# A four-layer graph network on one core: the second feed-forward product goes row tile by row tile, and small degree operations move

**Profiler page.** How to read it: one execution, slowest core, us unless ns; L and a number is a source line. 1 busy time by engine, 2 the same in 40 slices (tenths; PEclk the granted TensorE clock), 3 DMA queues, 4 the chain that set the end, 5 groups by cost and what they waited for, 6 DMA issues and landing times.

```text
span 470.3 us, 5919 instructions
## 1 busy us (share of the span) xinstructions
PE 450.2 (96%) x2096; PEld 326.7 (69%) x2096; DVE 310.4 (66%) x569; ACT 191.0 (41%) x266; POOL 150.0 (32%) x101
## 2 busy tenths in 40 slices
PE   8999999989899999799999999999999999999996
PEld 3456544434358888578778788888888888888765
DVE  5999868999997998953865836252263237134864
ACT  5898834537123440352632262133303332227230
POOL 4000033212112954454243444044434444344100
PEclk9999999989999999999999999999999999999999
DMA  8770007500000656145020222223221332020002
GB/s 275 160 294 1 1 2 168 101 0 0 1 1 1 149 144 200 24 79 191 1 64 27 91 89 91 89 89 113 90 91 32 115 144 77 14 89 1 0 1 89
DMA packets 24058, 37.48 MB, mean 80 GB/s; under 512 B 5728, under 2 KB 5984, under 8 KB 24032
## 3 DMA queue, kind: packets, MB, share of 16 engines
q1 hardware_dynamic: 21584, 32.80, 20.7%
q0 software_dynamic: 2160, 4.19, 5.2%
q10 hardware_dynamic: 288, 0.13, 0.1%
HBM read 36.07 MB, written 1.05 MB: 79 GB/s over the span
## 4 chain that ended last, share of the span: by engine, by line
PE 72%; DVE 16%; issue 5%; ACT 3%; POOL 2%; DVEq 1%; DMA 1%; POOLq 0%
PE ps L1240 16%; PE ps L1242 15%; PE ps L1241 15%; PE ps L1302 4%; PE ps L1313 4%; PE ps L1269 3%; PE ps L1268 3%; PE ps L1390 2%; DVE stats L762 2%; PE ps L1295 2%; DVE rsum L955 2%; DVE e_sb L395 1%; DVE one_src L836 1%; PE ps L1386 1%; PE ps L1412 1%
## 5 line engine op out<-in xcount | busy, mean ns | idle before, releaser
L473 POOL TENSOR_TENSOR w_lo<-w_stage,w_hi 128x1024 fp32r<-128x1024 f32 x21 | 51.6, 2456 | 136.4 <-ACT w_hi L559 125.7
L559 ACT ACTIVATE w_hi<-w_stage 128x2048 fp32r<-128x2048 f32 x22 | 42.0, 1909 | 53.4 <-PE ps L1242 53.4
L474 POOL TENSOR_TENSOR w_lo<-w_stage,w_hi 128x1024 fp32r<-128x1024 f32 x21 | 55.2, 2628 | 0.0
L1240 PE MATMUL ps<-w_hi,hid_hi 128*128 128x512 f32 x128 | 49.9, 390 | 0.5 <-DVE hid_lo L1151 0.5
L1242 PE MATMUL ps<-w_hi,hid_lo 128*128 128x512 f32 x128 | 49.8, 389 | 0.0
L1241 PE MATMUL ps<-w_lo,hid_hi 128*128 128x512 f32 x128 | 49.8, 389 | 0.0
L1240 PE MATMUL ps<-T_hi,w_hi 128*128 128x512 f32 (+1 forms) x112 | 41.0, 366 | 0.4 <-POOL w_lo L474 0.4
L1241 PE MATMUL ps<-T_lo,w_hi 128*128 128x512 f32 (+1 forms) x112 | 40.2, 359 | 0.0
L1242 PE MATMUL ps<-T_hi,w_lo 128*128 128x512 f32 (+1 forms) x112 | 40.2, 359 | 0.0
L1149 DVE TENSOR_SCALAR tmp<-ps,bl 128x512 f32<-128x512 f32 x16 | 12.0, 750 | 39.9 <-ACT hid_hi L713 39.9
L497 POOL TENSOR_TENSOR rstd<-vareps,scalars 128x1 f32<-128x1 f32 x24 | 15.9, 664 | 62.6 <-DVE vareps L764 62.6
(11 more groups left out here) (227 smaller groups left out, 984.4 us busy)
## 6 DMA issues: line engine op xcount, KB each, us to landing
w_stage<-in_L_gnn_Wr SPq DMA_DIRECT2D x8, 1024.0 KB, 5.3
w_stage<-in_L_gnn_Wl SPq DMA_DIRECT2D x8, 1024.0 KB, 5.0
w_stage<-in_L_gnn_W SPq DMA_DIRECT2D x5, 1024.0 KB, 5.7
x_sb<-in_x SPq DMA_DIRECT2D x4, 256.0 KB, 3.7
w_q<-in_L_gnn_Wq SPq DMA_DIRECT2D x1, 1024.0 KB, 7.8
w_k<-in_L_gnn_Wk SPq DMA_DIRECT2D x1, 1024.0 KB, 10.1
w_v<-in_L_gnn_Wv SPq DMA_DIRECT2D x1, 1024.0 KB, 5.7
w_o<-in_L_gnn_Wo SPq DMA_DIRECT2D x1, 1024.0 KB, 11.2
```

Source lines behind the costliest of these rows:

```text
L473: gp.tensor_tensor(w_lo[h][:, 0:2], stage[s][:, 0:2], f32(w_hi[h][:, 0:2]), ALU.subtract)
L474: gp.tensor_tensor(w_lo[h][:, 2:4], stage[s][:, 2:4], f32(w_hi[h][:, 2:4]), ALU.subtract)\
L559: nc.scalar.activation(w_hi[home(u)][:], stage[u % 2][:], ACT.Copy).then_inc(hi_made, 1)
L1240: nc.tensor.matmul(goal, a_hi, b_hi, start=start, stop=False, **kw)
```

**Starting point.**

| | before |
|---|---|
| median of 3 runs | 472.1 us (471.57 to 472.28) |
| the profiled execution | 472.32 us, span 470.3 us |
| TensorE (PE) busy | 450.2 us, 96% |
| VectorE (DVE) busy | 310.4 us, 66% |
| ScalarE (ACT) busy | 191.0 us, 41% |
| GpSimd (POOL) busy | 150.0 us, 32% |
| PE busy from 168.0 to 189.4 us (W2) | 21.40 of 21.40 us |
| PE busy from 189.4 to 209.5 us (small groups, beta) | 16.12 of 20.10 us |

**Reference program.**

```python
# layer 0, behind the attention
h1 = _layer_norm(x + attn_out, g1, be1)
ff = jax.nn.relu(h1 @ W1 + b1) @ W2 + b2          # W1 512x1024, W2 1024x512
x = x + _layer_norm(h1 + ff, g2, be2)
# layer 1
h = jnp.maximum(_layernorm(x), 0.0)
alpha = h @ wc
beta = h @ wn
sums = segment_sum(beta[dst], src)                # over edges
counts = segment_sum(ones, src)                   # degree of each node
x = x + alpha + sums / counts[:, None] + bias
```

**Change tried.** The second product is done row tile by row tile: the W2A half and the W2B half of tile 0, then both of tile 1, and so on, with the transposes of finished row tiles between. So both halves are split early. W2A goes to a third place (home 2, earlier used for WN) and its high part is made during the attention; W2B goes to home 0 and its high part is made before the activation of hidden tile 6; WN goes to home 1 and WC to home 2. The transposed low parts move into the row chains on VectorE, the order of the layer norms on GpSimd changes, the tiny degree operations move behind the last row chain, and the two small groups of matmuls move to banks 4 and 5, ahead of the last beta tile. GpSimd adds the b2 row before it makes the low part of W1B.

```diff
     hid_lo = place("hid_lo", [P, DT, N], F32R, rVZ + 3 * MAT)
-    w_hi.append(place("wn_hi", [P, 4, D], F32R, rVZ + 2 * MAT))
-    w_lo.append(place("wn_lo", [P, 4, D], F32R, rVZ + 3 * MAT))
+    w_hi.append(place("w_hi2", [P, 4, D], F32R, rVZ + 2 * MAT))
+    w_lo.append(place("w_lo2", [P, 4, D], F32R, rVZ + 3 * MAT))
     R4_hi = place("R4_hi", [P, NT, D], F32R, rVZ + 2 * MAT)
...
     ln_order = [(LN0, t) for t in range(NT)] + [(LN1, t) for t in range(NT)]
-    ln_order += [(LN2, 0)] + [x for t in range(1, NT) for x in ((LN2, t), (LN3, t - 1))] + [(LN3, NT - 1)]
+    ln_order += [(k, t) for t in range(NT) for k in (LN2, LN3)]
     ln_order += [(k, t) for k in (LN4, LN5) for t in range(NT)]
...
                 return first
-            if u == WN:
-                return pv_done, 2 * STEPS
-            return w_spent[u - 4] if u == WN + 2 else w_spent[u - 2]
+            if u == W2A:
+                return pv_done, 2 * (STEPS - 2)
+            return w_spent[u - 3] if u <= FIRST_EXPERT + 1 else w_spent[u - 2]
+        def hi_no(u):
+            return {W1B: 3, W2A: 2}.get(u, u + 1)
         def home(u):
-            return 2 if u == WN else u % 2
+            return {W2A: 2, W2B: 0, WN: 1, WC: 2}.get(u, u % 2)
...
             def split_lo(u):
-                gp.wait_ge(hi_made, u + 1)
+                gp.wait_ge(hi_made, hi_no(u))
                 gp.wait_ge(*w_free(u, (wo_done, NT)))
...
                 if k == 0:
-                    gp.wait_ge(hi_made, u + 1)
-                s = u % 2
-                ins = gp.tensor_tensor(w_lo[s][:, k], stage[s][:, k], f32(w_hi[s][:, k]), ALU.subtract)
+                    gp.wait_ge(hi_made, hi_no(u))
+                s, h = u % 2, home(u)
+                ins = gp.tensor_tensor(w_lo[h][:, k], stage[s][:, k], f32(w_hi[h][:, k]), ALU.subtract)
                 if k == DT - 1:
...
             gp.wait_ge(h_ready, NT)
+            gp.wait_ge(tr_done, tr_no(T1, NT - 1))
+            add_row("L0_gnn_b2", h_sb, b2_added)
             split_lo(W1B)
...
             gp.tensor_tensor(isd[:], deg_1[:], half_neg.to_broadcast([P, NT]), ALU.pow).then_inc(pow_made, 1)
-            gp.wait_ge(tr_done, tr_no(T1, NT - 1))
-            add_row("L0_gnn_b2", h_sb, b2_added)
             split_lo(W2A)
             split_lo(W2B)
-            split_lo(WN)
+            gp.wait_ge(*w_free(WN, None))
+            for k in range(DT):
+                split_lo_tile(WN, k)
             for k, t in ln_order[2 * NT:4 * NT]:
...
                     add_bias1(t - 1)
-            add_bias1(NT - 1)
+            gp.wait_ge(ln_out, ln_out_no(LN3, NT - 1))
             split_lo(WC)
+            add_bias1(NT - 1)
             split_lo(FIRST_EXPERT)
...
                     coarse_scores(i + 2, 0)
+            split_hi(W2A)
             attended_out(1)
...
             for j in range(FT):
-                if j == DT:
-                    split_hi(W2A)
+                if j == FT - 2:
+                    split_hi(W2B)
                 act.wait_ge(ff_done, j + 1)
...
                   .then_inc(ff_hi_made, 1)
-            split_hi(W2B)
             split_hi(WN)
-            for t in range(NT):
-                normalise(LN3, t, h_sb, x_sb, ACT.Relu)
-                if t == 0:
-                    act.wait_ge(reach_done, 1)
-                    nc.scalar.activation(reach_2[:], ps[:, 7, 0:2 * NT].rearrange("p (t w) -> p t w", t=NT), ACT.Copy)\
-                      .then_inc(reach_out, 1)
-                    act.wait_ge(deg_done, 1)
-                    nc.scalar.activation(inv_in_row[:], ps[:, 6, :], ACT.Copy).then_inc(deg_made, 1)
-                transposed_hi(T3, 4, t)
-                if t == NT - 2:
-                    split_hi(WC)
+            normalise(LN3, 0, h_sb, x_sb, ACT.Relu)
+            transposed_hi(T3, 4, 0)
+            normalise(LN3, 1, h_sb, x_sb, ACT.Relu)
+            transposed_hi(T3, 4, 1)
+            split_hi(WC)
+            normalise(LN3, 2, h_sb, x_sb, ACT.Relu)
+            transposed_hi(T3, 4, 2)
+            normalise(LN3, 3, h_sb, x_sb, ACT.Relu)
+            transposed_hi(T3, 4, 3)
+            act.wait_ge(reach_done, 1)
+            nc.scalar.activation(reach_2[:], ps[:, 4, 0:2 * NT].rearrange("p (t w) -> p t w", t=NT), ACT.Copy)\
+              .then_inc(reach_out, 1)
+            act.wait_ge(deg_done, 1)
+            nc.scalar.activation(inv_in_row[:], ps[:, 5, :], ACT.Copy).then_inc(deg_made, 1)
             for t in range(NT):
...
-            link(nc.vector.reciprocal(no_edge_nan[:], out_deg[:]))
-            link(nc.vector.tensor_scalar(no_edge_nan[:], no_edge_nan[:], 0.0, None, ALU.mult))
-            link(nc.vector.tensor_scalar(out_deg[:], out_deg[:], 1.0, None, ALU.max))
-            link(nc.vector.reciprocal(inv_out[:], out_deg[:]))
-            v.wait_ge(pow_made, 1)
-            link(nc.vector.tensor_copy(isd_2[:, :, 0], isd[:]))
-            nc.vector.tensor_tensor(isd_2[:, :, 1], isd[:], f32(isd_2[:, :, 0]), ALU.subtract).then_inc(isd_split, 1)
             v.wait_ge(ff_lo_made, FT)
-            for t in range(NT):
-                nc.vector.tensor_scalar(tmp[:, t, 0:P], ident[:], inv_in[:, t:t + 1], None, ALU.mult)\
-                  .then_inc(diag_made, 1)
+            def degree_columns():
+                link(nc.vector.reciprocal(no_edge_nan[:], out_deg[:]))
+                link(nc.vector.tensor_scalar(no_edge_nan[:], no_edge_nan[:], 0.0, None, ALU.mult))
+                link(nc.vector.tensor_scalar(out_deg[:], out_deg[:], 1.0, None, ALU.max))
+                nc.vector.reciprocal(inv_out[:], out_deg[:])
+                v.wait_ge(pow_made, 1)
+                link(nc.vector.tensor_copy(isd_2[:, :, 0], isd[:]))
+                nc.vector.tensor_tensor(isd_2[:, :, 1], isd[:], f32(isd_2[:, :, 0]), ALU.subtract)\
+                  .then_inc(isd_split, 1)
+                for t in range(NT):
+                    nc.vector.tensor_scalar(tmp[:, t, 0:P], ident[:], inv_in[:, t:t + 1], None, ALU.mult)\
+                      .then_inc(diag_made, 1)
             g2_row = wait_row(GAMMA2)
+            def x1_start(t):
+                n = ln_no(LN2, t)
+                link(nc.vector.scalar_tensor_tensor(h_sb[:, t, :], h_sb[:, t, :], moments[:, n - 1, 0:1], g2_row[:],
+                                                    ALU.subtract, ALU.mult))
             def x1_finish(t):
+                n = ln_no(LN2, t)
                 v.wait_ge(be2_added, 16)
-                link(norm_scaled(LN2, t, g2_row, x_sb[:, t, :], x_sb[:, t, :]))
+                v.wait_ge(ln_rstd, n)
+                link(nc.vector.scalar_tensor_tensor(x_sb[:, t, :], h_sb[:, t, :], rstd[:, n - 1:n], x_sb[:, t, :],
+                                                    ALU.mult, ALU.add))
                 norm_stats(LN3, t, x_sb)
-            for t in range(NT):
+            def y_in(t):
                 v.wait_ge(w2_done, t + 1)
...
                 ins.then_inc(y2_read, 1)
-                if t >= 2:
-                    norm_shift(LN3, t - 2)
                 v.wait_ge(y2_read, t + 1)
                 norm_stats(LN2, t, h_sb)
-                if 1 <= t < NT - 1:
-                    x1_finish(t - 1)
-            transposed_lo(T3, 4, 0)
-            x1_finish(NT - 2)
-            transposed_lo(T3, 4, 1)
-            norm_shift(LN3, NT - 2)
-            x1_finish(NT - 1)
-            transposed_lo(T3, 4, 2)
-            norm_shift(LN3, NT - 1)
-            transposed_lo(T3, 4, 3)
+            for t in range(NT):
+                y_in(t)
+                x1_start(t)
+                if t >= 2:
+                    transposed_lo(T3, 4, t - 2)
+                x1_finish(t)
+                if t == NT - 1:
+                    transposed_lo(T3, 4, NT - 2)
+                norm_shift(LN3, t)
+            degree_columns()
+            transposed_lo(T3, 4, NT - 1)
...
-            for half in range(2):
+            def w2_rows(t, half):
                 hi, lo = weights(W2A + half)
                 pe.wait_ge(ff_lo_made, DT * (half + 1))
-                for t in range(NT):
-                    for k in range(DT):
-                        f = half * DT + k
-                        last = mm3(ps[:, t, :], ff_hi[:, f, col(t)], ff_lo[:, f, col(t)], hi[:, k, :],
-                                   lo[:, k, :], f == 0, f == FT - 1)
-                    last.then_inc(w2_done if half else w2_half_done, 1)
-                if half == 0:
+                for k in range(DT):
+                    f = half * DT + k
+                    last = mm3(ps[:, t, :], ff_hi[:, f, col(t)], ff_lo[:, f, col(t)], hi[:, k, :], lo[:, k, :],
+                               f == 0, f == FT - 1)
+                last.then_inc(w2_done if half else w2_half_done, 1)
+            def row_transposes(t):
+                pe.wait_ge(ln_out, ln_out_no(LN3, t))
+                transposes(4 + t, t)
+            def beta_rows(t):
+                pe.wait_ge(tr_lo, split_no(T3, t))
+                pe.wait_ge(y2_read, t + 1)
```

(38 more changed lines are left out.)

**Outcome.** New time over old: 0.9967, so close to no change.

The changed kernel takes 470.25 us (median of 12 runs, 469.36 to 471.69) against 472.11 us before (12 runs). The ratio is 0.9967, 95% interval 0.9958 to 0.9977: a gain of about 0.3%. The profiled execution took 469.49 us, with a span of 467.7 us.

What follows compares the result with a forecast made beforehand. The prediction took TensorE to bound the kernel and summed 472.1 us before, plus a 2.6 us stall, minus a 1.5 us gain, to 473.2 us. Its range was 470.6 to 475.5 us, 8 in 10.

Steps and rivals of the forecast that it cites:

- the waits for normalised rows would vanish: Second layer, around the second product: TensorE idles 3.9 us in three waits; row-tile order gives chains twelve-product work to hide behind.
- the second half of row tile 0 would wait for the eighth low part of the hidden layer: Second product: all eight low parts needed 2.72 us after the hidden product; stall of 2.0 to 3.3 us, 2.6 in the middle.
- the 5.43 us of one low part in the old trace: Hidden layer: length of a low part ending behind GpSimd's work, against 0.69 us alone; one or two held up were forecast.
- the degree operations would be held up by GpSimd's work on WC: Ahead of the last transposed low part: they run when GpSimd starts WC's low part; about 1.9 us left for them.
- The 0.9 us set aside for a transposed low part: Part of the 4.3 us win left for a transposed low part that ends just behind the products ahead of it.
- the tail: Row chains and what follows: about 4.3 us won, less 0.9 us and about 1.9 us, leaving a gain of 1.5 us.
- the stall: TensorE's forecast wait for the last hidden low part, row tile 0, second half: 2.0 to 3.3 us, 2.6 in the middle.
- 4.3 us to be won: Stretch around the change: possible win from tile-by-tile order, before leaving 0.9 us and about 1.9 us of it.
- the wait for a weight's low part that it names beside them: TensorE in the stretch around the change: a few tenths idle for a low part of a weight, besides the 3.9 us.
- its likeliest case, a slower kernel: Whole kernel: slower by over 0.2%, chance 0.43, against 0.30 faster by over 0.2% and 0.27 within 0.2%.
- the two terms: The forecast's 2.6 us stall for low parts and its 1.5 us gain left from the waits for normalised rows.

**Why the prediction was wrong.**

The main cause of the gain is that TensorE no longer waits for the normalised rows of layer 1. Before, it stood idle for them three times, 3.9 us in all: the row tiles of the second product finished about 2.7 us apart, while the chain of two layer norms behind each keeps VectorE for some 5 us. Row tile by row tile, each chain runs beside the next tile's 5.4 us of products, and no such wait is left. With the old order, the old chains and the old places of the degree operations put back together, and the early splits kept, the 3.9 us returned and the kernel took 472.08 us, against 471.89 us for the kernel before in the same set of runs.

The order needs the second half of the change with it. With the row-tile order kept and only the tiny degree operations put back ahead of the first chain, that chain began 2.4 us later, TensorE waited 2.6 us for normalised rows and transposed low parts, and the kernel took 471.48 us. The stretch from the first matmul of the second product to the addition of the first alpha tile is 44.98 us before, 44.54 us in that run and 42.73 us in the changed kernel. Whether their new place alone would gain anything in the old order is not shown; with everything old put back they were done 4.7 us before VectorE began with the first finished row tile, and the 3.9 us were there all the same. Against the 3.9 us stand two new waits, 0.8 us and 0.9 us, so the stretch is 2.2 us shorter by the sum and 2.25 us by the profiles.

- That the waits for normalised rows would vanish was right.
- That the second half of row tile 0 would wait for the eighth low part of the hidden layer was right in kind and wrong in size: 2.0 to 3.3 us forecast, 2.6 us in the sum, 0.8 us measured. This is the step that failed. The forecast laid the 5.43 us of one low part in the old trace on the one or two low parts that run beside GpSimd's subtractions for W2B. They took 1.69 and 1.78 us. Each low part loses one hold-up and is done before the next tile comes, so there is no backlog.
- The one long low part of the old trace stood beside the subtractions for W2A, right behind the transfer that adds the b2 row. The diff moves that transfer ahead of the low part of W1B, and the forecast passed over the line. In the changed kernel the low part at this place takes 2.11 us. With the transfer put back alone it took 5.44 us again, TensorE waited 3.1 us, and the kernel took 475.48 us. That 3.1 us lies inside the forecast range by luck: the low parts beside the subtractions for W2B took 2.45 and 2.11 us there too, and it was the backlog behind the 5.44 us that reached TensorE.
- Why the place of the transfer matters is not shown. The spacing of GpSimd's two subtractions does not decide it: with the transfer just ahead they start 2.36 us apart (158.81 and 161.17) and VectorE's operation waits for both, but in the same run the next two start 2.35 us apart (164.96 and 167.31) and VectorE's operation is done 0.55 us behind the first. The transfer also shifts the subtractions against the hidden tiles by 1.5 us (158.81 against 157.30), and the issue and the shift were not tried apart.
- That the degree operations would be held up by GpSimd's work on WC was right, but they cost 0.9 us, not 1.9 us. Six of the tiny operations are done by 197.73 us, just as GpSimd begins at 197.66 us; only the diagonals are hit, 5.28 us for four. The 0.9 us set aside for a transposed low part was not needed either: at most 0.4 us went there, since the products behind the transposes at 193.41 us start 0.74 us behind them, against 0.36 us at 187.50 us. With the low part of WC held back the diagonals took 0.87 us and the kernel 469.55 and 469.51 us in two sets.
- So the tail gave about 3.9 - 0.9 = 3.0 us instead of 1.5 us, and the stall took 0.8 us instead of 2.6 us: two misses of about the same size. (The forecast's 4.3 us to be won is more than the 3.9 us of waits; the wait for a weight's low part that it names beside them is 0.4 us in both profiles.) The sum becomes 472.1 + 0.8 - 3.0 = 469.9 us. The shorter group of runs lies at 469.4 to 469.6 us; its profile is 0.8 us shorter ahead of the stretch, by the clock, and 0.4 us longer behind it.
- The clock was no term of the forecast, and it moves the median. In part of its runs the changed kernel loses 1.5 us and more: a run of 472.38 us has the granted clock at 0.55 and 0.60 from 202 to 210 us, that is, most of the time at the lower of the two levels, 1.2 instead of 2.4 GHz. Just there TensorE has sixteen tiny matmuls, four transposes and the 0.9 us wait for the diagonals. The clock was whole up to 202.2 us, at a mean of 0.92 to 202.4 us and at 0.50 behind, and the wait began at 202.15 us; so it fell early in the wait, and the tiny matmuls and transposes ahead of it may have as much part in it as the wait. The stretch defined above is 2.84 us longer than in a run of 469.49 us with the same waits. With the low part of WC held back, which removes that wait and leaves a later one of 0.5 us, none of nine runs lay above 469.88 us, while 12 of 22 of the changed kernel lay at 470.9 us or above. In the ten runs with the degree operations ahead of the first chain, where TensorE did not wait for the diagonals either, the mean clock was 0.996 or above, against 0.993 or below in 9 of those 22. What the runs between, 470.9 to 471.7 us, lose is not shown by a trace.
- The Trainium skill, "SBUF — State Buffer", section "Who interferes with whom", says that a VectorE instruction with two SBUF inputs contends with a GpSimd instruction that reads SBUF, and that one with at most one SBUF input outside the two-port modes does not. The trace agrees: in the changed kernel the low part with both inputs in SBUF took 2.11 us beside a subtraction against 0.69 us alone, and the transposed low part that reads PSUM took 0.69 us at 205.08 us of the kernel before, beside the subtraction of WC.

The interval of the prediction, 470.6 to 475.5 us, missed the measured 470.25 us by 0.35 us, and its likeliest case, a slower kernel, was on the wrong side. A second set of ten runs of the changed kernel had its median at 471.27 us, inside the interval. That would have been luck: only the share of runs with the fallen clock moved, and the two terms are missed all the same.

**What to carry to other kernels.**

Count how long an operation of VectorE with both inputs in SBUF will wait for GpSimd by where it stands, not by a single long one elsewhere in the old trace: one hold-up per arriving tile cost TensorE 0.8 us here, a backlog 3.1 us. When a new order gives the chains on VectorE room, clear that room too: the row-tile order with the degree operations still ahead of the chains shortened the stretch by 0.44 us, and with them behind by 2.25 us. Read every moved line of a diff, a DMA issue on GpSimd too. Where small matmul groups stand in the middle of a dense stretch, have their inputs ready ahead of them: in part of the runs a 0.9 us wait beside them went with 2.8 us more in the granted clock, and in nine runs with one wait more on GpSimd's side it did not.

**What the runs showed of the hardware.**

- The same binary has two lengths of the stretch from the first matmul of the second product to the addition of the first alpha tile, 42.73 and 45.57 us, with the same waits and the granted clock at 1.00 or at 0.55 to 0.60 over some 8 us. The Trainium skill, "TensorE: Matmul & The Clock Gate", section "HAM oscillation — how this bites in real kernels", puts the fall of the clock down to idle gaps; here it came some 0.2 us into a single gap of 0.9 us, behind sixteen tiny matmuls and four transposes, and the same gap in the run of 469.49 us brought no fall.
- In the kernel before, the clock was 0.57 from 98 to 102 us, behind a stretch with PE busy for 1.94 of 4 us; in the first profile of the changed kernel the same stretch was followed by a whole clock. The products of the attention are the same in both. W2 begins 0.8 us later in the kernel before (167.71 against 166.92 us). The kernel with the low part of WC held back shows the cost by itself: W2 begins at 166.93 us in the profile with a whole clock there, and at 167.55 us in the one with 0.60. Every run of the kernel before that has a mean clock on record lies at 0.996 or below, while 10 of 22 of the changed kernel lie at 1.0. Why was not found: with the half-by-half order put back, which leaves everything ahead of 98 us as in the changed kernel, all ten runs lay at 0.996 or below.
- With the b2 row put back, TensorE waited 3.1 us for the eighth low part, and the granted clock was 0.88 in the stretch of the wait (170 to 174 us) and 0.69 in the next. By an estimate from these rows the lower level cost about 1.3 us on top of the wait. A second fall in the same run, from 207 to 211 us, stands at the small matmul groups, as in the long run of the changed kernel.
